# All even batches' keys but the first kept turned for the second attention, and a new order of the keys in a partition

## What was changed

`k_kept` has room for all 16 even batches, and the even batch of every pair but the first is stored there and loaded back. In the second attention the context is loaded with twelve neighbouring keys in each partition (partition p holds keys 12p to 12p+11, one run of 6 KB), so that chunk c holds the keys 12p + c. In the first attention even batches are loaded in the same order, and `bias_max` reads the bias for them with a step of twelve elements (48 bytes); odd batches keep the order of before. The semaphore of the loads of kept keys becomes two, one for each buffer.

```diff
@@ -72,7 +72,7 @@
 
         q_rows = nc.dram_tensor("q_rows", (QROWS, NG, T), F16)
 
-        k_kept = nc.dram_tensor("k_kept", (B // 4, P, 2, KC * KE), F16)
+        k_kept = nc.dram_tensor("k_kept", (B // 2, P, 2, KC * KE), F16)
 
         def sem(name):
             return stack.enter_context(nc.semaphore(name))
@@ -285,7 +285,7 @@
         q2_scaled = sem("q2_scaled")
         q2_high = sem("q2_high")
         kept = sem("kept")
-        k2_in = sem("k2_in")
+        k2_in = [sem(f"k2_in{r}") for r in range(2)]
         k2_high = sem("k2_high")
         k2_low = sem("k2_low")
         p2_act = sem("p2_act")
@@ -330,6 +330,7 @@
         LATES = 16 * len(late)
         STORED = 16 * (TERMS * NG + sum(TERMS * HD * n < QROWS for _, n, _ in WINDOWS))
         ctx_v = ctx_.rearrange("b (c p) d -> b p c d", p=KP)
+        ctx_rows = ctx_.rearrange("b (p c) d -> b p (c d)", c=KC)
         bias_v = bias.rearrange("a h q k -> (a h q) k").rearrange("(t p) k -> p t k", p=P)
 
         def third(j):
@@ -713,7 +714,7 @@
 
 
         def is_kept(p):
-            return p % 2 == 1
+            return p > 0
 
         def turned_of(p):
             return (1,) if is_kept(p) else (0, 1)
@@ -762,13 +763,12 @@
 
         def second_attention_sync(sp):
             def load_turned(p):
-                sp.dma_start(k2_loaded[p % 2], k_kept[p // 2, :, :, :]).then_inc(k2_in, 16)
+                sp.dma_start(k2_loaded[p % 2], k_kept[p, :, :, :]).then_inc(k2_in[p % 2], 16)
 
             def load(p, w):
                 for u in range(2):
                     for rows in PARTS:
-                        sp.dma_start(kv2[w][u][rows, :].rearrange("p (c d) -> p c d", d=D),
-                                     ctx_v[2 * p + u, rows, :, :]).then_inc(ctx2_in[w][u], 16)
+                        sp.dma_start(kv2[w][u][rows, :], ctx_rows[2 * p + u, rows, :]).then_inc(ctx2_in[w][u], 16)
 
             sp.wait_ge(pad_zero, 2)
             for dst, src in late:
@@ -782,7 +782,7 @@
                 load(p, p)
             sp.wait_ge(hidden0, UNITS0)
             load(RING - 1, RING - 1)
-            sp.wait_ge(kept, 16 * (NP2 // 2))
+            sp.wait_ge(kept, 16 * (NP2 - 1))
             sp.wait_ge(y_part, 3 * PAIRS)
             load_turned(1)
             for p in range(NP2 - 2):
@@ -908,7 +908,7 @@
                     pe.wait_ge(probs2, p)
                 for j in range(TH):
                     if j == 0 and is_kept(p):
-                        pe.wait_ge(k2_in, 16 * (p // 2 + 1))
+                        pe.wait_ge(k2_in[p % 2], 16 * ((p + 1) // 2))
                     pe.wait_ge(k2_low, TH * (rounds_before(p + 1) - 1) + j + 1)
                     for i, (qh, kh) in enumerate(PRODUCTS):
                         even = k2_turned[r][0][:, kh, KT * j:KT * (j + 1)]
@@ -1171,7 +1171,10 @@
         def _(sp):
             def load_keys(b, w):
                 for rows in PARTS:
-                    sp.dma_start(ring[w][rows, :].rearrange("p (c d) -> p c d", d=D), ctx_v[b, rows, :, :]).then_inc(keys_in[w], 16)
+                    if b % 2 == 0:
+                        sp.dma_start(ring[w][rows, :], ctx_rows[b, rows, :]).then_inc(keys_in[w], 16)
+                    else:
+                        sp.dma_start(ring[w][rows, :].rearrange("p (c d) -> p c d", d=D), ctx_v[b, rows, :, :]).then_inc(keys_in[w], 16)
 
             def stack_keys(b, u):
 
@@ -1182,8 +1185,8 @@
                     for term, half in enumerate((0, 0, 1)):
                         sp.dma_start(kst[HD * n * term:HD * n * (term + 1), u, KTE * TH * g:KTE * TH * (g + 1)],
                                      keys_T[u][HD * h0:HD * (h0 + n), half, :]).then_inc(kst_in[u], 16)
-                if b % 4 == 2:
-                    sp.dma_start(k_kept[b // 4, :, :, :], keys_T[u][:, :, :]).then_inc(kept, 16)
+                if b > 0 and b % 2 == 0:
+                    sp.dma_start(k_kept[b // 2, :, :, :], keys_T[u][:, :, :]).then_inc(kept, 16)
 
             def load_queries(b, u):
                 sp.dma_start(qs[0:QROWS, u, :, :], q_rows[:, :, bass.ds(S * b, S)]).then_inc(qs_in[u], 16)
@@ -1299,7 +1302,7 @@
                         add_heads(b - 1)
                     if b == B - 1 and t == 1:
                         pool.wait_ge(kst_in[0], STACKED * (B // 2))
-                        pool.wait_ge(kept, 16 * (NP2 // 2))
+                        pool.wait_ge(kept, 16 * (NP2 - 1))
                         pool.wait_ge(kt_done, TH * B)
                         pool.memset(sel_pad, 0.0).then_inc(pad_zero, 1)
                         pool.memset(b2_sb, 0.0).then_inc(pad_zero, 1)
@@ -1329,8 +1332,8 @@
                 act.wait_ge(kt_raw, TH * b + j + 1)
                 if b > 1:
                     act.wait_ge(kst_in[b % 2], STACKED * (b // 2))
-                    if b % 4 == 0:
-                        act.wait_ge(kept, 16 * (b // 4))
+                    if b > 2 and b % 2 == 0:
+                        act.wait_ge(kept, 16 * (b // 2 - 1))
                 act.activation(keys_T[b % 2][:, :, KTE * j:KTE * (j + 1)], ps_kt[:, :, 0:KTE], ACT.Copy).then_inc(kt_done, 1)
 
             def own_heads(b):
@@ -1446,8 +1449,12 @@
                 dve.wait_ge(scored, TH * n + j + 1)
                 if n >= SLOTS:
                     dve.wait_ge(t_raw, TH * (n - SLOTS) + j + 1)
+                own = bias_sb[:, t, :].rearrange("p (k c) -> p c k", c=KC)[:, CT * j:CT * (j + 1), :]
+                if n // TILES % 2:
+                    own = bias_sb[:, t, KT * j:KT * (j + 1)].rearrange("p (c k) -> p c k", k=KP)
                 dve.tensor_tensor_reduce(
-                    out=sc[:, s, KT * j:KT * (j + 1)], in0=ps_s[:, j, 0:KT], in1=bias_sb[:, t, KT * j:KT * (j + 1)],
+                    out=sc[:, s, KT * j:KT * (j + 1)].rearrange("p (c k) -> p c k", k=KP),
+                    in0=ps_s[:, j, 0:KT].rearrange("p (c k) -> p c k", k=KP), in1=own,
                     scale=SCALE0, scalar=-3.0e38, op0=ALU.add, op1=ALU.max,
                     accum_out=mx[:, s, j:j + 1]).then_inc(biased, 1)
 
```

## The program it belongs to

```python
x = x + tanh(g_xattn[0]) * L0_xattn(layernorm(x), ctx, ctx, bias, w_out)   # 16 heads of 8, bias (1, 16, 56, 1500)
x = x + tanh(g_ffn[0])   * L0_ffn(layernorm(x), ...)                       # 8 experts, top 2
x = x + tanh(g_xattn[1]) * L1_xattn(layernorm(x), ctx, ctx, scale)         # one head of 128
x = x + tanh(g_ffn[1])   * L1_ffn(layernorm(x), ...)                       # 8 experts, top 2

# L0_xattn
logits = einsum('bhqd,bhkd->bhqk', q, k) + bias
weights = softmax(logits / sqrt(8))
attn = einsum('bhqk,bhkd->bhqd', weights, v); out = combine(attn) @ w_out
# L1_xattn
out = einsum('bqk,bkd->bqd', softmax(einsum('bqd,bkd->bqk', q, k) * scale), v)
```

## The kernel as it stood

| | |
|---|---|
| time, median of 3 runs | 1158.23 us (1156.3 to 1161.31) |
| the profiled execution's own time | 1158.76 us |
| its span in the profile | 1156.9 us |
| TensorE busy | 1091.5 us (94%) |
| VectorE busy | 783.0 us (68%) |
| ScalarE busy | 784.5 us (68%) |
| GpSimd busy | 636.1 us (55%) |
| chain that ended last, share of TensorE | 90% |
| DMA packets | 152830, 126.89 MB; under 2 KB 131704 |

### One profiled run, no edit

The page is one execution under the profiler, slowest core; times in us unless marked ns, Lnnn a source line. Parts: engine busy times, 40 slices in busy tenths (PEclk is TensorE's granted clock), DMA queues, the critical chain, the costliest instruction groups (busy, mean ns, idle before and its releaser), DMA issues.

```text
span 1156.9 us, 33809 instructions
## 1 busy us (share of the span) xinstructions
PE 1091.5 (94%) x13396; PEld 896.6 (77%) x13396; DVE 783.0 (68%) x2163; ACT 784.5 (68%) x1414; POOL 636.1 (55%) x635
## 2 busy tenths in 40 slices
PE   5369999999999999999999999999899999899997
PEld 3349999999999999999999999795588788445554
DVE  2156777777777777777777777646566663778886
ACT  3147777777777777777777776545366563799997
POOL 1077888888888888888888887635511100000000
PEclk9569999999999999999999999999999998999999
DMA  6674445445445445445535434149089990000000
GB/s 154 159 216 124 114 104 132 109 109 133 113 104 132 125 94 138 120 92 135 128 87 142 124 85 113 40 148 212 28 187 215 214 216 2 1 1 9 4 6 17
DMA packets 152830, 126.89 MB, mean 110 GB/s; under 512 B 30900, under 2 KB 131704, under 8 KB 152672
## 3 DMA queue, kind: packets, MB, share of 16 engines
q1 hardware_dynamic: 152288, 123.72, 44.9%
q10 hardware_dynamic: 384, 1.00, 0.4%
HBM read 68.98 MB, written 9.26 MB: 68 GB/s over the span
## 4 chain that ended last, share of the span: by engine, by line
PE 90%; DVE 2%; ACT 2%; DMA 2%; POOL 2%; SPq 1%; issue 1%; DVEq 0%; ACTq 0%
PE ps_t L1580 25%; PE ps_o L1595 14%; PE ps_s L1570 13%; PE ps_s L986 4%; PE ps_o L959 4%; PE ps_m L1545 3%; PE ps_m L998 3%; PE ps_o L998 3%; PE ps_t L740 3%; PE ps_s L918 3%; PE ps_t L940 2%; PE ps_m L1611 2%; PE ps_t L986 1%; PE ps_o L1604 1%; DMA kvx<-in_ctx_dram 1%
## 5 line engine op out<-in xcount | busy, mean ns | idle before, releaser
L1449 DVE CUSTOM_DVE_ANT_0 sc<-ps_s,bias_sb 128x500 f32<-128x500 f32 x672 | 442.1, 675 | 195.2 <-PE ps_s L1570 190.8
L1369 ACT ACTIVATE ptT<-ps_t 125x512 f32<-125x512 f32 x672 | 383.1, 614 | 192.2 <-PE ps_t L1580 183.8
L1580 PEld LDWEIGHTS ps_t<-id_sb,sc 128*125 128x125 f32 x2688 | 402.5, 189 | 23.1 <-issue 0.6
L1580 PE MATMUL ps_t<-id_sb,sc 128*125 128x128 f32 x2688 | 405.9, 273 | 0.0
L1269 POOL TENSOR_SCALAR sc<-sc,negmax 128x1500 f32<-128x1500 f32 x224 | 340.1, 1518 | 114.3 <-DVE negmax L1457 114.3
L1570 PE MATMUL ps_s<-kst,qbd 120*128 120x500 f16 (+2 forms) x672 | 257.3, 384 | 25.5 <-POOL qbd L1254 24.1
L1595 PE MATMUL ps_o<-ptT,vp 125*32 125x112 f32 x6144 | 173.3, 261 | 0.6 <-issue 0.6
L1595 PEld LDWEIGHTS ps_o<-ptT,vp 125*32 125x32 f32 x6144 | 142.9, 110 | 15.8 <-issue 0.8
L1254 POOL TENSOR_TENSOR qbd<-qs,window_sb 120x280 f16<-120x280 f16 (+2 forms) x160 | 85.4, 558 | 39.2 <-DMA qs<-q_rows 39.2
L1570 PEld LDWEIGHTS ps_s<-kst,qbd 120*128 120x128 f16 (+2 forms) x672 | 67.3, 100 | 46.5 <-POOL qbd L1254 25.1
L1101 DVE TENSOR_TENSOR kst<-kst 128x448 f16<-128x448 f32 x128 | 77.7, 623 | 32.4 <-ACT kst L1079 31.6
(11 more groups left out here) (224 smaller groups left out, 1492.7 us busy)
## 6 DMA issues: line engine op xcount, KB each, us to landing
kv<-in_ctx_dram SPq DMA_DIRECT2D x24, 672.0 KB
kst<-kT SPq DMA_DIRECT2D x96, 118.1 KB
kst<-hl SPq DMA_DIRECT2D x96, 118.1 KB
kvx<-in_ctx_dram SPq DMA_DIRECT2D x12, 672.0 KB
kst<-in_ctx_dram SPq DMA_DIRECT2D x12, 672.0 KB
kst<-kT SPq DMA_DIRECT2D x96, 70.9 KB
kst<-hl SPq DMA_DIRECT2D x96, 70.9 KB
k_kept<-kT SPq DMA_DIRECT2D x8, 756.0 KB, 4.7
```

The lines of the kernel that those rows point to most:

```text
L1369: act.activation(turned(t, q), ps_t[0:KP, q, :].rearrange("p (c r) -> p c r", r=P), ACT.Exp).then_inc(probs, 1)
L1449: dve.tensor_tensor_reduce(out=sc[:, s, KT * j:KT * (j + 1)], in0=ps_s[:, j, 0:KT], in1=bias_sb[:, t, KT * j:KT * (j + 1)], scale=SCALE0, ...
L1580: last = pe.transpose(ps_t[0:KP, q, P * c:P * (c + 1)], sc[:, slot(n), KP * cc:KP * (cc + 1)], id_sb[:, :])
```

## Expected

The prediction took the second attention to be bound by TensorE. From 1158 us it took 10 us for removed transposes and 1 us for earlier key loads, giving 1147 us, between 1139 and 1236.

## Timing with the edit

Change in run time: +3.2%.

The changed kernel takes 1195.07 us (median of 4 runs, 1190.28 to 1199.84), against 1157.26 us for the kernel before beside it: a ratio of 1.0322 with a 95% interval from 1.027 to 1.0373. It is slower, by 37.8 us. The profiled execution took 1199.84 us, with a span of 1198.0 us against 1156.9 us before. It was the slowest of the four runs, so differences read from its trace come out a few microseconds above that of the medians.

What follows compares the result with a forecast made beforehand.

Steps and rivals of the forecast that it cites:

- the seven blocks of transposes: Second attention: keeping the even keys of pairs 2 to 14 removes seven blocks of twelve transposes, 1.45 us each, 10.2 us.
- the 11 us in the sum: Whole kernel: 10 us for removed transposes in the second attention and 1 us for key loads landing sooner.
- first loads of keys that land sooner: Second attention: the first loads of keys land a little sooner, for about 1 us.
- First failed step: First attention: VectorE reads the bias with a 48-byte step in sixteen of 32 batches; no cost in the sum.
- the bound beside the sum: First attention: TensorE's 21.61 us a batch beside VectorE's 15.91 would hide up to about 270 ns per bias operation.
- the forecast's strongest rival: First attention: stride halves the rate, VectorE needs 26.8 us per even batch, kernel about 1232 us; slower overall had chance 0.30.
- Second failed step: Second attention: a pair's 2.3 MB in 7.87 us, some 295 GB/s, fits, as 6 KB bias rows ran at 423 GB/s.
- the seven additional stores: First attention: seven more stores of kept keys hide, as the DMA share there is 0.44.

## Looking back

### Why the prediction was wrong

The forecast was 1147 us, between 1139 and 1236, faster with a chance of 0.62; the kernel took 1195.07 us and was slower. The main cause is that two costs outweigh a real gain. In the profiled runs, the 48-byte step of the bias read made the first attention about 25 us longer. The loads of the second attention, sent to 112 and 13 partitions in two transfers, could not keep up with TensorE, and made it 16 us longer instead of 10 us shorter.

- **The gain was sized rightly, but only shows with both costs gone.** The forecast was that the seven blocks of transposes lie on the path, for 10 us. With the bias read at a unit step (other bias values in even batches, the same work) and the context loaded 128 partitions at a time, the kernel took 1151.09 us beside 1160.32 us for the kernel before: 9.2 us of the 11 us in the sum. The 1 us in it for first loads of keys that land sooner does not show: the first score starts at 59.5 us, and at 59.6 before. The first pairs of the changed kernel, fed from loads made ahead, took 7.88 us each, as forecast.
- **First failed step: the stride of 48 bytes was a term that the sum put at nothing.** No row showed its price, as the forecast said itself. Measured, an operation on 128 x 500 elements went from 675 to 1045 ns. With a unit step in the same two-level pattern it took 674 ns, the first attention 711.8 us instead of 737.7, and the kernel 1168.08 us. This agrees with the bound beside the sum, by which up to about 270 ns more for each operation would hide: 370 ns did not. By the trace of before, VectorE with its 21 such operations a batch then needs 15.91 + 21 x 0.37 = 23.7 us in an even batch, 2.1 us more than TensorE's 21.61, for sixteen batches 33 us; 25.1 us were seen. The step also held up GpSimd: in the chain of waits its late shift is followed by the late query blocks, and these by the first score of the next batch.
- **The Trainium skill has the direction of this cost, the trace its size.** The Trainium skill, page "SBUF — State Buffer", section "Door 1: The DMA port swizzle", says that SBUF is read in lines of 16 bytes, that consecutive accesses within one line run at full bandwidth, and that each access to a new line pays a penalty. This case's trace agrees: with every element in a line of its own, 500 elements took 370 ns longer. It was less than in the forecast's strongest rival, which had the rate halved, 520 ns more for each operation, and 1232 us for the kernel.
- **Second failed step: the rate of the loads was taken from the wrong row.** The forecast had a pair's loads fit at some 295 GB/s. It read 423 GB/s from the bias loads, whose rows are 6 KB, and gave that rate to the context loads because their rows became 6 KB too. But the bias goes to 128 partitions in one transfer, the context to 112 and 13 in two. With the same 6 KB rows the stage's loads came at 233 GB/s on average with the engines full, and the 2.31 MB of a pair took 10.5 us rather than the 7.87 us that TensorE needs. With 128 partitions in one transfer the same stage ran at 294 GB/s with a share of 76.9%, each pair in 7.87 us, and the kernel took 1176.02 us instead of 1195.07.
- **The length of a row mattered less than the split.** With the additional kept keys alone, and the 512-byte pieces and the unit step of before, the kernel took 1177.51 us. With 6 KB rows and a unit step it took 1168.08 us, so the long rows were worth about 9 us (239 GB/s instead of 210; 146.4 us in the second attention instead of 155.7). The changed kernel has the same loads with 6 KB rows, and its second attention took 155.6 us; why it is not 146.4 there is open. The 13 partitions were not the main cost: with 16 in their place the kernel still took 1189.86 us. That leaves the transfer of 112, or the split in two as such, which no run tells apart.
- **The trace of before held a sign, though not a decisive one.** In its stretch from 56 to 72 us (40 slices), the first context batch follows the bias, and the rate falls from over 400 GB/s to between 210 and 350:

```profile
GB/s 100 25 238 100 135 405 345 330 345 450 420 420 420 420 435 420 405 450 420 420 390 450 387 294 347 271 270 238 259 210 45 43 204 91 197 98 194 91 129 121
```

There the context still came in pieces of 512 bytes, so the fall could be put down to these. The same stretch of the kernel after shows it although the rows of both are now about 6 KB:

```profile
DMA  3599489999999989998999999999710152626456
GB/s 50 76 228 135 150 360 420 450 405 390 420 450 450 405 375 450 465 420 360 420 465 420 381 430 246 261 261 261 184 31 0 60 197 91 204 83 197 98 113 149
```

The slices around 420 are the bias, those at 261 the context in 112 and 13 partitions, both with the engines at nine tenths.

- **The Trainium skill bears on the split, and the runs show its price.** The Trainium skill, page "DMA: Bandwidth & Descriptors", section "The descriptor swizzle", says that in a transfer to 128 partitions each of the 16 engines writes the partitions of one port of SBUF. No run here shows which engine took which row, nor that this is the reason. What the runs show is that a row of 6144 bytes took 234 ns with 128 partitions in one transfer, and about 420 ns in the split transfers.

That the seven additional stores would hide in the first attention held: with all of them there, and the bias read with a unit step, that stage took 711.8 us, and 712.6 before.

### What to carry to other kernels

Take a transfer rate from a row that has the same partitions as the transfer to be judged, and not only the same row length; where a batch has 125 rows, loading 128 in one transfer, three of them unused, was worth about 19 us here. Before an operand of a busy engine is given a step over several elements, find the engine's slack per operation in the stage (270 ns here) and measure the step's cost first; 370 ns was enough to make it the slowest engine in those batches. When transposes are traded for loads, set the bytes per period against the rate that this stage's loads have reached, as the DMA engines stood full in it already.

### What the hardware showed that was not expected

- VectorE read 500 f32 elements with a step of 48 bytes, the other operand in PSUM, in 1045 ns, and with a unit step and a gap after every 125 in 674 ns: 0.74 ns more for each element.
- With the context loaded to 112 and 13 partitions, the second attention's loads, kept keys included, came at 210 to 239 GB/s with full engines: 210 in pieces of 512 bytes, 233 in rows of 6 KB, and 239 in such rows with the bias read at a unit step. With 128 partitions in a single transfer, slices of the same stage reached over 420 GB/s.
- The kept keys, themselves loaded to 128 partitions in one transfer, were slowed beside the split loads: the median packet of 6048 bytes took about 400 ns there and 231 ns beside loads of 128 partitions.
